# Two-layer graph LSTM: fp16 state by a second scalar_tensor_tensor, unrolled gathers that read the index tile directly, nodes laid over partitions in runs

## The edit

The high part of h is no longer cast from h in fp32 but computed once more from the gate and tanh(c), by the same scalar_tensor_tensor with an fp16 output. The index tile is no longer staged: GpSimd's loop over the steps is unrolled in the program, and each gather reads its column of `idx`; the copies and semaphores of `stage` go. Node p*32 + b is now on partition p, block b, so that the transfers of x, the indices, the table, h1_rows and the output have longer contiguous runs; the indices are loaded in one transfer, first. ScalarE's waits for h in fp32 become waits for the high part.

```diff
@@ -55,8 +55,7 @@
         def sem(name):
             return ctx.enter_context(nc.semaphore(name))
 
-        idx = sb("idx", [P, NBLK, DEG + 1], i32)
-        stage = sb("stage", [P, NT, BPT], i32)
+        idx = sb("idx", [P, NBLK, DEG], i32)
         ident = sb("ident", [P, P])
         x_in = sb("x_in", [P, NBLK, C])
         x_split = sb("x_split", [P, 2, N], fp16)
@@ -100,9 +99,7 @@
         PARTS = ((w_hi, 0), (w_lo, 0), (w_hi, 1))
 
         x_loaded = [sem(f"x_loaded{k}") for k in range(NT)]
-        idx0_loaded = sem("idx0_loaded")
         idx_loaded = sem("idx_loaded")
-        idx_wrapped = sem("idx_wrapped")
         wih_loaded = sem("wih_loaded")
         first_b_loaded = sem("first_b_loaded")
         later_loaded = sem("later_loaded")
@@ -117,9 +114,7 @@
         table_psum = sem("table_psum")
         table_evac = sem("table_evac")
         table_stored = [sem(f"table_stored{k}") for k in range(ROWSLOTS)]
-        staged = sem("staged")
         gathered = [sem(f"gathered{k}") for k in range(ROWSLOTS)]
-        gather_turn = sem("gather_turn")
         rows_free = sem("rows_free")
         in_gathered = [sem(f"in_gathered{k}") for k in range(NT)]
         inT_psum = sem("inT_psum")
@@ -164,6 +159,13 @@
         def tl(j):
             return slice(j * TILE, (j + 1) * TILE)
 
+        def tb(k):
+            return slice(k * BPT, (k + 1) * BPT)
+
+        def by_blocks(rows_of_nodes):
+
+            return rows_of_nodes.rearrange("(p b) c -> p b c", p=P)
+
         WIH, WHH, WLR = range(W_GROUPS)
         GROUPS = [(layer, g) for layer in range(LAYERS) for g in range(W_GROUPS)]
         LATER_LOADS = 8 * LAYERS + 2 - 3
@@ -198,15 +200,10 @@
         @block.sync
         def _(sp):
 
-            idx_dram = src.rearrange("(b p t) -> p b t", p=P, t=DEG)
-            sp.dma_start(idx[:, 0:BPT, 0:DEG], idx_dram[:, 0:BPT, :]).then_inc(idx0_loaded, 16)
-
-            for k in range(NT):
-                sp.dma_start(x_in[:, k * BPT:(k + 1) * BPT, :],
-                             x[k * TILE:(k + 1) * TILE, :].rearrange("(b p) c -> p b c", p=P)
-                             ).then_inc(x_loaded[k], 16)
-                if k == 1:
-                    sp.dma_start(idx[:, BPT:, 0:DEG], idx_dram[:, BPT:, :]).then_inc(idx_loaded, 16)
+            sp.dma_start(idx[:, :, :], src.rearrange("(p b t) -> p b t", p=P, t=DEG)).then_inc(idx_loaded, 16)
+
+            for k in range(NT):
+                sp.dma_start(x_in[:, tb(k), :], by_blocks(x)[:, tb(k), :]).then_inc(x_loaded[k], 16)
 
             load_w(sp, 0, NQ, NQ, whh, later_loaded)
             for layer in range(LAYERS):
@@ -230,19 +227,18 @@
 
                     for k in range(NT):
                         sp.wait_ge(h1_rows_ready, k + 1)
-                        sp.dma_start(h1_rows[k * TILE:(k + 1) * TILE, :].rearrange("(b p) c -> p b c", p=P),
+                        sp.dma_start(by_blocks(h1_rows)[:, tb(k), :],
                                      h1_out[:, k % H1SLOTS, :].rearrange("p (b c) -> p b c", c=C)
                                      ).then_inc(h1_stored[k % H1SLOTS], 16)
                 for m in range(NBLK // HALF):
                     n = layer * NT + m * HALF // BPT
                     b = m * HALF % BPT
                     sp.wait_ge(table_evac, layer * NBLK + (m + 1) * HALF)
-                    sp.dma_start(table[layer][m * HALF * P:(m + 1) * HALF * P, :].rearrange("(b p) g -> p b g", p=P),
+                    sp.dma_start(by_blocks(table[layer])[:, m * HALF:(m + 1) * HALF, :],
                                  rows[:, n % ROWSLOTS, b:b + HALF, :]).then_inc(table_stored[n % ROWSLOTS], 16)
             for k in range(NT):
                 sp.wait_ge(y_ready, (k + 1) * BPT)
-                sp.dma_start(out[k * TILE:(k + 1) * TILE, :].rearrange("(b p) c -> p b c", p=P),
-                             y[:, k * BPT:(k + 1) * BPT, :]).then_inc(stored, 16)
+                sp.dma_start(by_blocks(out)[:, tb(k), :], y[:, tb(k), :]).then_inc(stored, 16)
             sp.wait_ge(stored, 16 * NT)
 
         @block.gpsimd
@@ -255,8 +251,6 @@
             def gather_inputs(layer, source):
 
                 for j in range(NT):
-                    if layer == 0 and j == 1:
-                        pool.wait_ge(idx_loaded, 16)
                     for b in range(BPT):
                         n = j * BPT + b
                         nc.gpsimd.indirect_dma_start(
@@ -269,19 +263,16 @@
                     tile = layer * LOOPED + (t - 1) * NT + j
                     slot = j % ROWSLOTS
 
-                    pool.wait_ge(rows_free, tile + 1)
-
-                    pool.wait_ge(staged, tile + 1)
-
-                    pool.sem_inc(gather_turn, 1)
+                    if tile >= ROWSLOTS:
+                        pool.wait_ge(rows_free, tile - ROWSLOTS + 1)
                     for b in range(BPT):
+                        n = j * BPT + b
                         nc.gpsimd.indirect_dma_start(
                             rows[:, slot, b, :], None, table[layer],
-                            bass.IndirectOffsetOnAxis(stage[:, j, b:b + 1].bitcast(u32), 0)
+                            bass.IndirectOffsetOnAxis(idx[:, n, t:t + 1].bitcast(u32), 0)
                         ).then_inc(gathered[slot], 16)
 
-            pool.sem_inc(rows_free, ROWSLOTS)
-            pool.wait_ge(idx0_loaded, 16)
+            pool.wait_ge(idx_loaded, 16)
             for layer in range(LAYERS):
                 if layer == 1:
                     for k in range(H1SLOTS):
@@ -291,7 +282,7 @@
                 for k in range(ROWSLOTS):
 
                     pool.wait_ge(table_stored[k], 2 * 16 * (layer + 1) * NT // ROWSLOTS)
-                with pool.Fori(1, DEG) as t:
+                for t in range(1, DEG):
                     gather_step(layer, t)
 
             pool.wait_ge(later_loaded, 16 * LATER_LOADS)
@@ -478,7 +469,7 @@
                 act.wait_ge(c_ready, tile + 1)
                 if reused:
 
-                    act.wait_ge(h32_ready, tile - 1)
+                    act.wait_ge(hi_ready, tile - 1)
                 nc.scalar.activation(tanc[:, j % 2, :], cg[:, j, :], ACT.Tanh).then_inc(tanc_ready, 1)
 
             def act_first(layer):
@@ -494,7 +485,7 @@
                     act.wait_ge(gates_ready, tile + 1)
 
                     if layer > 0 or j >= SIGSLOTS:
-                        act.wait_ge(h32_ready, tile - SIGSLOTS + 1)
+                        act.wait_ge(hi_ready, tile - SIGSLOTS + 1)
                     if layer > 0 or j >= 2:
                         act.wait_ge(c_ready, tile - 1)
 
@@ -600,8 +591,9 @@
                                                ALU.mult, ALU.mult).then_inc(h32_ready, 1)
 
             def h_split(tile, j):
+                nc.vector.scalar_tensor_tensor(h_hi[:, tl(j)], sig[:, j % SIGSLOTS, 2, :], H_SCALE, tanc[:, j % 2, :],
+                                               ALU.mult, ALU.mult).then_inc(hi_ready, 1)
                 dve.wait_ge(h32_ready, tile + 1)
-                nc.vector.tensor_copy(h_hi[:, tl(j)], h32[:, j % 2, :]).then_inc(hi_ready, 1)
                 dve.wait_ge(hi_ready, tile + 1)
                 nc.vector.tensor_tensor(h_lo[:, tl(j)], h32[:, j % 2, :], h_hi[:, tl(j)], ALU.subtract
                                         ).then_inc(h_ready, 1)
@@ -636,8 +628,6 @@
                     dve.wait_ge(prod_ready, tile + 1 - NT * (layer + 1))
                     nc.vector.tensor_tensor(cg[:, j, :], prod[:, j % 2, 0, :], prod[:, j % 2, 1, :], ALU.add
                                             ).then_inc(c_ready, 1)
-
-                    nc.vector.tensor_copy(stage[:, j, :], idx[:, j * BPT:(j + 1) * BPT, t + 1]).then_inc(staged, 1)
                     h_split(tile - 1, (j - 1) % NT)
 
             def all_steps(layer):
@@ -663,13 +653,6 @@
                 table_rows(0, k, 4)
                 if k + 2 < NT:
                     x_low(k + 2)
-                if k == 4:
-
-                    dve.wait_ge(idx0_loaded, 16)
-                    dve.wait_ge(idx_loaded, 16)
-                    nc.vector.tensor_copy(stage[:, :, :].rearrange("p j b -> p (j b)"), idx[:, :, 1]
-                                          ).then_inc(staged, NT)
-                    nc.vector.tensor_copy(idx[:, :, DEG], idx[:, :, 1]).then_inc(idx_wrapped, 1)
             for n in range(1, len(GROUPS)):
                 split_weights(n)
             dve.wait_ge(later_loaded, 16 * LATER_LOADS)
@@ -678,7 +661,6 @@
                 nc.vector.tensor_tensor(biasT[:, layer, :], bT_in[:, layer, 0, :], bT_in[:, layer, 1, :], ALU.add
                                         ).then_inc(biasT_ready, 1)
             dve.wait_ge(bias_ready, 2)
-            dve.wait_ge(idx_wrapped, 1)
             all_steps(0)
             for j in range(NT):
                 dve.wait_ge(h1_hi, j + 1)
```

## The program it belongs to

```python
def step(carry, x_t):
    h, c = carry
    g = x_t @ wih.T + h @ whh.T + b
    i, f, gg, o = jnp.split(g, 4, axis=-1)
    c = jax.nn.sigmoid(f) * c + jax.nn.sigmoid(i) * jnp.tanh(gg)
    h = jax.nn.sigmoid(o) * jnp.tanh(c)
    return ((h, c), None)

def _sage_conv(x, src, wih, whh, bih, bhh, wl, bl, wr):
    n, c = x.shape
    d = src.shape[0] // n
    msgs = x[src].reshape(n, d, c)
    aggr = _lstm_last(jnp.swapaxes(msgs, 0, 1), wih, whh, bih, bhh)
    return aggr @ wl.T + bl + x @ wr.T

h = jax.nn.relu(_sage_conv(x, src, *conv1))
x = _layernorm(x + _sage_conv(h, src, *conv2), axis=-1)
```

## The kernel as it stood

| what | value |
|---|---|
| time, median of 3 runs | 2947.46 us (2946.27 to 2947.93) |
| span of the profiled execution | 2943.4 us |
| TensorE matmul busy | 2390.5 us (81%) |
| VectorE busy | 1908.3 us (65%) |
| ScalarE busy | 1310.7 us (45%) |
| GpSimd busy | 2240.1 us (76%) |
| DMA | 550.66 MB, mean 187 GB/s |
| chain that ended last | POOL 52%, issue 42%, PE 2%, DVE 2%, DMA 1% |

### Its profile

The page is one execution under the profiler, slowest core; times in us unless marked ns, Lnnn a source line. Parts: engine busy times, 40 slices in busy tenths (PEclk is TensorE's granted clock), DMA queues, the critical chain, the costliest instruction groups (busy, mean ns, idle before and its releaser), DMA issues.

```text
span 2943.4 us, 42081 instructions
## 1 busy us (share of the span) xinstructions
PE 2390.5 (81%) x14660; PEld 1497.9 (51%) x14660; DVE 1908.3 (65%) x3255; ACT 1310.7 (45%) x1659; POOL 2240.1 (76%) x2062
## 2 busy tenths in 40 slices
PE   7988888888888888888888888888888888888885
PEld 4655555555555555555445555555555555555554
DVE  6766666666666666666676666666666666666667
ACT  4544444444444444444444444444444444444444
POOL 6777777777777777777477777777777777777774
PEclk9999999999999999999999999999999999999998
DMA  8666666666666666666466666666666666666663
GB/s 261 180 187 187 188 189 187 188 188 187 188 188 187 188 187 188 188 188 187 143 222 188 188 187 186 188 188 187 188 188 187 188 188 187 188 187 187 187 187 113
DMA packets 191953, 550.66 MB, mean 187 GB/s; under 512 B 40256, under 2 KB 55232, under 8 KB 191936
## 3 DMA queue, kind: packets, MB, share of 16 engines
q0 software_dynamic: 160768, 524.42, 61.8%
q1 hardware_dynamic: 30352, 25.24, 2.7%
q10 hardware_dynamic: 816, 0.79, 0.1%
HBM read 529.34 MB, written 20.97 MB: 187 GB/s over the span
## 4 chain that ended last, share of the span: by engine, by line
POOL 52%; issue 42%; PE 2%; DVE 2%; DMA 1%; ACT 0%; POOLq 0%; SPq 0%; ACTq 0%; DVEq 0%
POOL rows L278 51%; PE ps L341 2%; POOL cg L262 1%; DVE rows L593 1%; DVE cg L637 0%; DMA idx<-in_src 0%; PE ps L378 0%; DMA rows<-table,stage 0%; DVE stats L711 0%; POOLq L294 0%; DMA cg<-in_x,idx 0%; DVE x_in L707 0%; PE ps L427 0%; PE ps L423 0%; DVE prod L632 0%
## 5 line engine op out<-in xcount | busy, mean ns | idle before, releaser
L278 POOL DMA_INDIRECT rows<-table,stage x1984 | 2168.0, 1093 | 612.5 <-issue 609.1
L519 ACT ACTIVATE sig<-ps 128x1536 f32<-128x1536 f32 x496 | 720.1, 1452 | 1532.4 <-PE ps L341 1530.3
L378 PE MATMUL ps<-ident,rows 128*128 128x128 f32 x7936 | 972.6, 276 | 501.0 <-DMA rows<-table,stage 501.0
L378 PEld LDWEIGHTS ps<-ident,rows 128*128 128x128 f32 x7936 | 858.7, 140 | 739.7 <-issue 693.5
L632 DVE TENSOR_TENSOR prod<-sig,cg 128x1024 f32<-128x1024 f32 x496 | 607.9, 1226 | 963.5 <-ACT cg L521 963.5
L341 PE MATMUL ps<-h_hi,w_hi 128*128 128x512 f16 x2048 | 776.8, 379 | 3.1 <-DVE h_lo L614 2.6
L341 PE MATMUL ps<-h_lo,w_hi 128*128 128x512 f16 x2048 | 776.9, 379 | 0.0
L341 PE MATMUL ps<-h_hi,w_lo 128*128 128x512 f16 x2048 | 776.9, 379 | 0.0
L606 DVE TENSOR_TENSOR h_lo<-h,h_hi 128x512 f16<-128x512 f32 x512 | 355.1, 694 | 17.4
L599 DVE SCALAR_TENSOR_TENSOR h<-sig,tanc 128x512 f32<-128x512 f32 x512 | 350.6, 685 | 0.0
L637 DVE TENSOR_TENSOR cg<-prod 128x512 f32<-128x512 f32 x496 | 349.8, 705 | 0.0
(11 more groups left out here) (71 smaller groups left out, 345.1 us busy)
## 6 DMA issues: line engine op xcount, KB each, us to landing
rows<-table,stage POOLq DMA_INDIRECT x1984, 3.7
table<-rows SPq DMA_DIRECT2D x32, 512.0 KB, 6.5
x_in<-in_x SPq DMA_DIRECT2D x8, 256.0 KB, 5.3
h_rows<-prod SPq DMA_DIRECT2D x8, 256.0 KB, 2.3
out<-x_in SPq DMA_DIRECT2D x8, 256.0 KB, 2.3
cg<-in_x,idx POOLq DMA_INDIRECT x32, 5.9
w_in<-in_L_gnn_conv_whh SPq DMA_DIRECT2D x2, 256.0 KB
cg<-h_rows,idx POOLq DMA_INDIRECT x32, 3.2
```

The lines of the kernel that those rows point to most:

```text
L278: nc.gpsimd.indirect_dma_start(rows[:, slot, b, :], None, table[layer], bass.IndirectOffsetOnAxis(stage[:, j, b:b + 1].bitcast(u32), 0)).t ...
L378: last = nc.tensor.matmul(ps[:, bank + q, blk(b)], rows[:, slot, b, blk(q)], ident[:, :], start=b == 0, stop=False, is_transpose=True, ski ...
L519: nc.scalar.activation(sig[:, j % SIGSLOTS, :, :], ps[:, bank:bank + 3, :], ACT.Sigmoid, scale=1.0 / Z_SCALE)
```

## Timing with the edit

About level: a run takes 0.34% more time than it did.

The changed kernel takes 2958.31 us (median of 6 runs, 2956.98 to 2960.16) against 2947.63 us (median of 6, 2946.27 to 2948.76): ratio 1.0034, 95% interval 1.0024 to 1.0045. It is slower by about 10 us. The profiled execution has a span of 2956.2 us.

The account below looks back on a forecast made before the run. The prediction took GpSimd's gathers to bound the kernel where the change acts. From 2947.5 us it added 5 for the new instruction and took off 4 for index loading and wider runs: 2948 us, range 2900 to 3010.

Parts of the forecast that it names:

- GpSimd's gathers bound the kernel where the change acts: GpSimd: gathers fill 2168.0 us, with 612.5 us of pure issue time before them, and the engine waits for nobody.
- The long gather: GpSimd, one per tile: 1.63 us against 0.95 us free, read as the scalar_tensor_tensor for h holding off its last quarter.
- The cast is harmless: VectorE: the removed 0.41 us cast falls in the next gather's early part and hits little.
- the new instruction brings 0 to 0.1 us per tile: VectorE's second scalar_tensor_tensor just misses or touches the next gather: 0 to +50 us over 496 tiles, put at +5.
- Unrolling gains nothing: GpSimd's loop: no gain, since unrolled input gathers show the same 0.30 us gap.
- The index tile in one transfer, first, and wider runs: Head and stores: about -3 us from most of a 3.83 us stall, perhaps -1 from wider store runs.
- The rival by which the 0.6 us per tile fall away without copy and cast: GpSimd: copy and cast, not the scalar_tensor_tensor for h, stretch the gather; removing them gives about 2675 us.
- The rival by which any unbroken run of two-source instructions holds gathers off throughout: VectorE against GpSimd: the run grows by the second scalar_tensor_tensor and subtraction, up to 2 x 0.6 us per tile, past 3200 us.
- The sum: Whole kernel: 2947.5 + 5 - 4 = 2948 us; faster 0.34, within 0.2% 0.28, slower 0.38.

## Afterwards

### Why the kernel became 0.34% slower, and where the prediction was right and wrong

**The main cause.** GpSimd issues indirect gathers back to back, four per tile of 512 nodes; one takes 0.945 us, with 0.30 us of gap. A gather that starts while a VectorE instruction with both inputs in SBUF runs is held, and gets longer by what is left of that instruction less 0.13 us. Before, one gather per tile was held, by `prod`, the 1.23 us product. The new fp16 instruction is longer than what it replaced (0.72 us for the cast's 0.41 and the copy's 0.20, of which VectorE overlapped part), so the subtraction for h_lo, the low part of h, stands 0.27 us later against the gathers. The next gather, which had started just as it ended, now starts 0.27 us before its end and is held for that less 0.13 us: 498 gathers are held 0.144 us each, 71.5 us in all. With the cast put back and all else of the change kept the kernel took 0.9978 (0.9969 to 0.9987) of the time before, with the change whole 1.0034 (1.0024 to 1.0045). So the instruction for h_hi, the high part, costs 0.0056 x 2947 = 16.5 us (12 to 21), and the rest of the change gives back 0.0022 x 2944 = 6.5 us. Put alone into the kernel before, with its waits, the new instruction gave 1.0067 (1.0053 to 1.0081).

**Why 71.5 us of hold cost only 16.5 us.** Of the 492 gathers that prod held before the change, 480 were the last of the four gathers of the tile two places on; the others stand in the first tiles of a layer. That closes a loop: from the end of a tile's last gather to the start of that tile's prod pass 9.13 us before the change (landing, transposes, matmuls, ScalarE); prod releases the gather 1.10 us after its own start (1.23 - 0.13), which then needs 0.945 us; and this is two tiles on. The period is (9.13 + 1.10 + 0.945) / 2 = 5.59 us, and the trace shows 5.589 and 5.591 in the two layers. A hold on one of the free gathers does not stand in this sum. It makes the last gather start later, nearer to the end of prod, and that gather's own hold falls (286.1 to 236.4 us in all). What remains is that the 9.13 us become 9.20 after the change: (9.20 + 2.045) / 2 = 5.62, as the trace shows, 0.034 us per tile and 17 us over 496 tiles. The 0.07 us lie in the landing of that last gather: from the gather's end to the landing of its rows pass 2.44 us before and 2.51 us after, and 2.44 us again with the cast put back. They go with the shorter hold. In the changed kernel's first layer the 9.20 us were 9.41 us for the 36 tiles whose last gather was held under 0.3 us, with 2.72 us to the landing, and 9.08 us for the 33 held over 0.7 us, with 2.40 us. So a last gather that follows sooner on the one before it lands later after its end. Why it does was not tried.

Point by point:

- *GpSimd's gathers bound the kernel where the change acts, and the engine waits for nobody*: half right. In the loops GpSimd is never idle but for its gaps, and the cost did come through the gathers: VectorE's busy time grew by 95.5 us and the kernel by 10.7. But how long the held gather lasts, and with it the period, is set by the loop above, through landing, TensorE, ScalarE and prod, which the prediction did not have. As long as prod holds the last gather, the time of the other three does not stand in that sum.
- *The long gather comes from the scalar_tensor_tensor for h, which holds off a gather's last quarter, while plain tensor_tensors do not*: wrong, and this was the step that failed. It rested on the gather ending 0.22 us after that instruction. But that instruction runs right behind prod, so the gather ends as regularly 0.82 us after prod. The counterexample that was used, a gather of 0.95 us that ran into prod (it started at 1014.74, prod at 1015.25), had started before prod; it shows only that the start matters. With both scalar_tensor_tensors of the changed kernel turned into tensor_tensors it took 1.002 (1.0011 to 1.0029) of the time before, not the 0.91 of this reading; with both left alone and prod cut in two halves it took 0.9494 (0.9478 to 0.951).
- *The cast is harmless, and the new instruction brings 0 to 0.1 us per tile, partly given back by a shift of phase; +5 us*: right in direction, undersized. It was said to touch the gather that starts with it. That gather is not touched (0.95 us); the next is, by 0.14 us, behind h_lo, which the new instruction pushes back. The term measured +16.5 us against +5. That it was added time at all, and small, is luck: the time comes by a subtraction that the prediction took for harmless.
- *Unrolling gains nothing*: right, the gap between gathers is 0.30 us in both kernels.
- *The index tile in one transfer, first, and wider runs: -4 us*: right in kind; the first looped gather starts 4.9 us earlier, and with the cast put back the gain of all the rest is 6.5 us (3.8 to 9.1). The two parts of the term were not measured apart.
- *The rival by which the 0.6 us per tile fall away without copy and cast (2675 us)*: excluded; copy and cast are gone and the hold behind prod stayed at 0.48 us. *The rival by which any unbroken run of two-source instructions holds gathers off throughout (over 3200 us)*: right in which instructions hold, wrong in how long; the held gather is let in at the boundary between two such instructions, as with the two halves of prod.
- The sum gave 2948 us with 0.38 for slower; the time was 2958.3 us. The two terms that were off, +11 us in the new instruction and -2.5 us in the rest, make about that difference. That 2958.3 lies within 2900 to 3010 us does not bear out the account of the long gather, which was wrong.

### What to carry to other kernels

Where GpSimd issues indirect DMAs back to back, compare the start of each with VectorE's two-input instructions, not its end with whatever ends nearby, and check the rule on gathers that were not delayed too. What counts is how long a single two-input instruction runs and where the gathers' starts fall, not VectorE's busy time: cutting one long product in two raised VectorE's busy time from 2003.8 to 2045.3 us and took 5.4% off the changed kernel. And where such a hold closes a loop over several tiles, write the loop as a sum: only what stands in that sum changes the period, and other delays are taken up by a shorter hold.

### What the runs showed of the hardware

- The hold ends 0.13 us before the recorded end of the VectorE instruction, in prod, h, h_lo and both halves of prod alike, as a tensor_tensor and as a scalar_tensor_tensor. It needs both inputs in SBUF (63 gathers of the kernels before and after that started within an instruction with one input in PSUM took 0.94 to 0.95 us) and a start at least about 0.05 us after the instruction's (over the six traces 1606 of 1608 gathers that started 0.00 to 0.03 us after were not held, and all 98 that started 0.05 to 0.12 us after were).
- It works the other way too, weakly. A two-input instruction that starts together with a gather takes about 0.04 us longer: the new one for h_hi took 0.724 us in the 489 tiles where a gather started with it and 0.683 us in the other 23. The cast took 0.46 us where it started with a gather (in the changed kernel with the cast put back) and 0.41 us where it started 0.12 us after one (before the change).
- The cast was not seen to hold gathers: 491 gathers before the change, during which it started 0.11 or 0.12 us after their own start, took 0.95 us. The Trainium skill, page "SBUF — State Buffer", section "🔬 SBUF: two separate sides", warns that an fp32 copy from SBUF to SBUF in a two-port mode keeps GpSimd from writing its descriptors. The cast took 0.41 us for 512 elements per partition, where h took 0.68, but no gather here shows that hold. No gather started later in a cast than together with it, so the traces do not say whether one that did would be held.
